# TensorE's program written out in full where it was a loop of five trips

## The chip, the cores and the metric

One core of one Trainium2 chip. The metric is the device time of one execution in microseconds. A core has five engines that each run a program of their own and wait for each other by semaphores: TensorE (PE, with its weight loads as PEld), VectorE (DVE), ScalarE (ACT), GpSimd (POOL) and SyncE (SP), which here only issues transfers. "ACTq" or "PEldq" in a view is the part of an engine that runs branches, register and semaphore instructions.

## The reference

```python
B, M, D = 2048, 32, 16          # 64 outputs a layer, three layers
x0 = embeddings                 # (2048, 32, 16)
xk = x0
for W in (W0, W1, W2):          # (32, 32, 64), (32, 64, 64), (32, 64, 64)
    xk = relu(einsum('bmd,bhd,mhk->bkd', x0, xk, W))
    outs.append(sum(xk, axis=2))
return concatenate(outs, axis=1)          # (2048, 192)
```

Each layer multiplies every pair (m, h) of rows of x0 and xk element by element, weighs the products with W and sums them over m and h. All of it is in 32-bit floats.

## The kernel before

The 2048 x 16 columns (b, d) are cut into 32 pairs of 2 x 512 columns. Sixteen periods (NPERIOD) work on two pairs each. A period has six stages k = 0 to 5 (STAGES): two of layer 0 (k = 0 and 2), two of layer 1 (k = 3 and 4) and two of layer 2 (k = 1 and 5); the one at k = 1 finishes the pair of the period before, so period 0 has no k = 1, and one more stage k = 1 follows after the last period.

In a stage the products x0 * xk are made in chunks of 128 partitions x 2 x 1024 columns. VectorE makes some (line 376) into a ring of three buffers zv, and signals zv_ready; GpSimd makes others (line 314) into a ring of four buffers zp, and signals zp_ready. TensorE multiplies each chunk by weights (line 571) into one of two PSUM accumulators, and signals zv_used or zp_used after each chunk. A stage of layer 0 has three chunks of VectorE, the last of half size (PE_ORDER0); the others have eight chunks, five of VectorE and three of GpSimd (PE_ORDER), beginning with one of VectorE. The trace records two matmuls for each call, so a full chunk is 8 matmuls, a stage of layer 0 is 20, another one 64, a period 296, and three periods 888.

ScalarE takes the relu out of PSUM (line 430, signal act_ready), copies it back as the factor xk for the next stages (lines 445, 474, 487), and VectorE sums it over d (line 342). SyncE loads x0 in turned copies and stores the sums.

The order of the work is written out by hand. Each engine has its own program, and each wait names a count. The class When gives these counts: n(per_period, const) is a plain number where its u is None, and an expression in the loop's variable u where it isn't. Each of TensorE, VectorE, ScalarE and GpSimd runs period 0 with plain numbers, then a loop of five trips (TRIPS) of three periods each (PER_TRIP) with counts in u; SyncE has a loop of four trips of its own. No engine's loop makes it wait for the others.

TensorE's part begins at line 548. stage(w, k) waits for act_ready (line 553), so that the accumulator is free, and ahead of each chunk for zv_ready (line 558) or zp_ready (line 563); the matmuls are at line 571; period(w) runs the six stages; the loop is at line 586. ScalarE's loop is at line 534.

VectorE's first chunk of stage k = 1 goes into the buffer that the first chunk of k = 0 had, and likewise k = 3 after k = 2, since stages of layer 0 have three chunks and the ring three buffers: it waits at line 374 for zv_used.

Of the kernel before, what the change touches and what calls it, by code (L numbers as in the profile page):

```python
# [28 lines left out]
NPERIOD = NPAIR // 2  # L29
PER_TRIP = 3  # L30
TRIPS = (NPERIOD - 1) // PER_TRIP
# [35 lines left out]
def half_of(w, k):  # L67

    return 0 if w.tc == NPERIOD else k % 2


def set_ord(w, k):
    if w.tc == NPERIOD:
        return 3, 0
    return (3, k // 2) if k % 2 == 0 else (3, k // 2 - 1)
# [8 lines left out]
def big_ord(k):  # L84

    return {1: -1, 3: 0, 4: 1, 5: 2}[k]


def vec_ord(tc, k):

    if tc == NPERIOD:
        return -VEC_CH
    return VEC_START[k] - (0 if tc == 0 and k == 0 else 5)
# [33 lines left out]
def build(nc, xt, w0, w0t, w1, w2, out):  # L127
# [7 lines left out]
    with ctx:  # L135
# [411 lines left out]
        @block.tensor  # L547
        def _(pe):
            def stage(w, k):
                layer, dp = STAGES[k]  # L550
                per, c0 = set_ord(w, k)
                if w.u is not None or 3 * w.tc + c0 > 0:
                    pe.wait_ge(act_ready[half_of(w, k)], w.n(per, c0))
                order = PE_ORDER if layer else PE_ORDER0
                for pos, (who, c) in enumerate(order):
                    if who == "v":
                        zo = vec_ord(w.tc, k)
                        pe.wait_ge(zv_ready, w.n(VEC_ALL, zo + c + 1))
                        s, a0 = (VEC_CHUNKS if layer else VEC_CHUNKS0)[c]
                        z = zv[:, (VEC_ALL * w.tc + zo + c) % NZV]  # L560
                    else:
                        o = big_ord(k)
                        pe.wait_ge(zp_ready, w.n(12, POOL_CH * o + c + 1))
                        s, a0 = 1, CH * c
                        z = zp[:, (POOL_CH * (4 * w.tc + o) + c) % NZP]
                    na = CH if layer else min(CH, A0 - a0)
                    for i in range(na):
                        lhsT = w_sb[layer][:, a0 + i, s, :] if layer else w0_sb[:, a0 + i, :]
                        first, end = pos == 0 and i == 0, pos == len(order) - 1 and i == na - 1
                        for blk in range(2):  # L570
                            last = nc.tensor.matmul(acc[half_of(w, k)][K * blk:K * blk + K, :], lhsT,  # L571
                                                    z[:, i, BLK * blk:BLK * blk + BLK], start=first, stop=end)
                    last.then_inc(zv_used if who == "v" else zp_used, 1)

            def period(w):
                for k in range(6):
                    if not (w.tc == 0 and k == 1):
                        if w.tc == 0 and k == 3:
                            pe.wait_ge(w12_landed[1], 16)
                        if w.tc == 0 and k == 5:  # L580
                            pe.wait_ge(w12_landed[2], 16)
                        stage(w, k)

            pe.wait_ge(w0_summed, 1)
            period(When(0))
            with pe.Fori(0, TRIPS) as u:
                for j in range(PER_TRIP):
                    period(When(1 + j, u))
            stage(When(NPERIOD), 1)


# [23 lines left out]
```

## Time and profile before

| | us |
|---|---|
| median of 3 runs | 1056.58 |
| lowest and highest | 1055.75, 1057.59 |
| the profiled execution | 1056.36 |
| its span, first to last instruction | 1054.5 |
| TensorE busy | 1023.5 |
| VectorE busy | 948.3 |
| GpSimd busy | 872.4 |
| ScalarE busy | 775.9 |

The granted TensorE clock was 0.997 of full speed over the span. Times in the rows are microseconds from the start of the span, unless they are marked ns. Busy means that an instruction of the engine was running; ends of matmuls are modelled, so matmuls that follow each other closely show as one piece.

### The profile page before, as it was taken

Reading aid. Unit: us, or ns where it says so; the run is one execution under the profiler, and the core shown is the slowest. Engines: PE = TensorE matmul, PEld = TensorE weight load, DVE = VectorE, ACT = ScalarE, POOL = GpSimd, SP = SyncE. Lnnn points to the kernel's source line nnn. Section 1 sums busy time; section 2 is a strip of 40 time slices with the busy share of each in tenths; the row PEclk is TensorE's granted clock in tenths of the full one; section 3 lists DMA queues with packets and bytes.
Section 4 is the critical chain, followed back from the end, with each engine's and each line's share of the span. In section 5 each row is a group of like instructions: output and inputs, shape, how many; then the busy total and the mean of one; then the engine's idle time right before and its main releaser. Section 6 shows DMA issues by size and latency. Waiting matters only on the chain.

```text
span 1054.5 us, 16347 instructions
## 1 busy us (share of the span) xinstructions
PE 1023.5 (97%) x4736; PEld 340.5 (32%) x4736; DVE 948.3 (90%) x531; ACT 775.9 (74%) x1313; POOL 872.4 (83%) x198
## 2 busy tenths in 40 slices
PE   2799999999999999999999999999999999999998
PEld 0243333333333333333333333333333333333332
DVE  2889899898999999899998998989899898998986
ACT  2786878776787776877878786777877778777782
POOL 0798978969889797878969788797888898789695
PEclk9899999999999999999999999999999999999999
DMA  9979479393874839659286782938859196692500
GB/s 238 250 186 233 111 172 212 73 227 84 201 183 107 196 92 234 139 130 235 69 189 148 178 205 66 232 89 194 191 118 237 39 228 147 151 223 59 126 1 8
DMA packets 67459, 163.51 MB, mean 155 GB/s; under 512 B 27936, under 2 KB 28192, under 8 KB 67360
## 3 DMA queue, kind: packets, MB, share of 16 engines
q1 hardware_dynamic: 66304, 160.49, 65.9%
q10 hardware_dynamic: 1056, 1.84, 0.6%
q8 instruction: 45, 0.74, 0.3%
q14 instruction: 54, 0.44, 0.1%
HBM read 160.69 MB, written 9.96 MB: 162 GB/s over the span
## 4 chain that ended last, share of the span: by engine, by line
PE 89%; issue 3%; DVE 2%; ACT 2%; DMA 2%; SPq 1%; ACTq 0%; DVEq 0%
PE acc L571 89%; DVE zv L376 2%; DMA x0rot<-x_twice 2%; ACT half L445 1%; SPq L200 1%; ACT xk L487 0%; DVE sums L342 0%; DMA x_twice<-xt 0%; SPq L193 0%; ACT act_sb L430 0%; DVEq L374 0%; SPq L213 0%; SPq L226 0%; ACTq L534 0%; DVE rows L348 0%
## 5 line engine op out<-in xcount | busy, mean ns | idle before, releaser
L314 POOL TENSOR_TENSOR zp<-x0rot,half 128x2048 f32<-128x2048 f32 x192 | 871.8, 4571 | 169.8 <-ACT half L445 168.6
L376 DVE TENSOR_TENSOR zv<-x0rot,xk 128x2048 f32<-128x2048 f32 (+1 forms) x416 | 894.0, 2199 | 91.0 <-ACT xk L445 58.3
L571 PE MATMUL acc<-zv,w_sb 128*64 128x512 f32 x3200 | 726.0, 596 | 27.0 <-DVE zv L376 26.2
L571 PEld LDWEIGHTS acc<-zv,w_sb 128*64 128x64 f32 x3200 | 229.1, 137 | 490.9 <-issue 427.2
L571 PE MATMUL acc<-zp,w_sb 128*64 128x512 f32 x1536 | 362.4, 592 | 0.0
L445 ACT COPY xk<-act_sb 32x512 f32<-32x512 f32 x512 | 297.3, 581 | 63.4 <-DVE zv L376 57.2
L445 ACT COPY half<-act_sb 32x512 f32<-32x512 f32 x512 | 315.5, 616 | 18.6 <-issue 11.4
L430 ACT ACTIVATE act_sb<-acc 128x512 f32<-128x512 f32 x96 | 57.3, 597 | 172.7 <-PE acc L571 172.2
L571 PEld LDWEIGHTS acc<-zp,w_sb 128*64 128x64 f32 x1536 | 111.4, 137 | 218.3 <-issue 216.0
L474 ACT COPY xk<-half 128x512 f32<-128x512 f32 x128 | 70.9, 586 | 1.6
L342 DVE TENSOR_REDUCE sums<-act_sb 128x32 f32<-128x512 f32 x96 | 65.1, 678 | 5.2 <-ACT act_sb L430 5.2
L487 ACT COPY xk<-x0rep 128x512 f32<-128x512 f32 x64 | 35.4, 588 | 9.6 <-DMA x0rep<-xt 9.2
L487 ACT ACT_TABLE_LOAD x1 | 1.3, 1283 | 9.3 <-issue 9.3
L334 DVE TENSOR_TENSOR w_sb<-w_sb,w0t_sb 128x320 f32<-128x320 f32 x1 | 0.5, 493 | 7.5 <-DMA w0t_sb<-w0t 7.5
L348 DVE STREAM_TRANSPOSE rows<-sums 128x192 f32<-128x192 f32 (+2 forms) x18 | 6.2, 348 | 0.1
L297 POOL MEMSET w_sb<- 128x64 f32 x1 | 0.2, 151 | 0.3 <-POOLq L609 0.3
L298 POOL MEMSET w0t_sb<- 128x320 f32 x1 | 0.4, 364 | 0.0
L609 POOL MEMSET const-float32-0.0<- 128x1 f32 x1 | 0.1, 98 | 0.2 <-issue 0.2
L609 POOL MEMSET const-bfloat16-1.0<- 128x1 bf16 x1 | 0.1, 102 | 0.0
L609 POOL MEMSET const-uint8-127<- 128x1 uint8 x1 | 0.1, 102 | 0.0
L609 POOL MEMSET const-float32-1.0<- 128x1 f32 x1 | 0.1, 98 | 0.0
## 6 DMA issues: line engine op xcount, KB each, us to landing
x0rot<-x_twice SPq DMA_DIRECT2D x380, 256.0 KB, 7.8
x0rot<-x_twice SPq DMA_DIRECT2D x254, 128.0 KB, 8.4
x0rep<-xt SPq DMA_DIRECT2D x126, 128.0 KB, 3.0
x_twice<-xt SPq DMA_DIRECT2D x64, 128.0 KB, 10.2
out<-rows SPq DMA_DIRECT2D x124, 12.0 KB, 6.6
x0rot<-x_twice ACTq DMA_DIRECT2D x4, 256.0 KB, 6.9
w_sb<-w SPq DMA_DIRECT2D x2, 512.0 KB, 17.1
x0rep<-xt ACTq DMA_DIRECT2D x2, 128.0 KB, 2.8
```

The lines of the kernel that those rows point to most:

```text
L200: eng.dma_start(x0rot[M * q:M * q + M, slot, a0:a0 + na, :], src).then_inc(x_landed[slot][g], 16)
L298: nc.gpsimd.memset(w0t_sb[:], 0.0).then_inc(w0_zeroed, 1)
L314: i = nc.gpsimd.tensor_tensor(zp[:, zi], x0rot[:, slot, CH * c:CH * c + CH, :], half1[:, o % 2, :].unsqueeze(1).to_broadcast([128, CH, PAI ...
L334: nc.vector.tensor_tensor(w0_sb[:], w0_sb[:], w0t_sb[:], ALU.add).then_inc(w0_summed, 1)
L342: nc.vector.tensor_reduce(sums[:, (2 * w.tc + dp) % RING, layer, :], act_sb[:, h, :].rearrange("p (b d) -> p b d", d=D), axis=AX.X, op=ALU ...
L348: nc.vector.transpose(rows[:, at, layers, :], sums[:, at, layers, :]).then_inc(rows_turned, 1)
L376: i = nc.vector.tensor_tensor(zv[:, z % NZV, 0:na], x0rot[:, slot, a:a + na, :], xk[:, :].unsqueeze(1).to_broadcast([128, na, PAIRW]), ALU ...
L430: nc.scalar.activation(act_sb[:, h, :], acc[h][:, :], ACT.Relu).then_inc(act_ready[h], 1)
L445: last = nc.scalar.copy(dst[32 * q:32 * q + 32, BLK * blk:BLK * blk + BLK], act_sb[row:row + 32, parity, :])
L474: last = nc.scalar.copy(xk1[:, BLK * blk:BLK * blk + BLK], half1[:, o % 2, BLK * blk:BLK * blk + BLK])
L487: last = nc.scalar.copy(xk0[k % 2][:, BLK * blk:BLK * blk + BLK], x0rep[:, e, BLK * blk:BLK * blk + BLK])
L571: last = nc.tensor.matmul(acc[half_of(w, k)][K * blk:K * blk + K, :], lhsT, z[:, i, BLK * blk:BLK * blk + BLK], start=first, stop=end)
```

## The change

TensorE's program has no loop any more. All sixteen periods are written out, and each wait's count is a plain number, as it was in period 0. The other engines' programs stay as they are.

```diff
             pe.wait_ge(w0_summed, 1)
-            period(When(0))
-            with pe.Fori(0, TRIPS) as u:
-                for j in range(PER_TRIP):
-                    period(When(1 + j, u))
+            for t in range(NPERIOD):
+                period(When(t))
             stage(When(NPERIOD), 1)
```

## Rows read from the trace of the kernel before

**Rows 1.** The page, busy time, share of the span and count of instructions.

```profile
PE 1023.5 (97%) x4736; PEld 340.5 (32%) x4736; DVE 948.3 (90%) x531; ACT 775.9 (74%) x1313; POOL 872.4 (83%) x198
```

**Rows 2.** The chain that ended last: start us, us, what.

```profile
37.93 0.14 issue
38.06 218.48 PE acc L571 x1016
...
257.05 3.10 issue
...
275.24 172.96 PE acc L571 x804
...
466.68 0.04 issue
466.72 172.96 PE acc L571 x804
...
658.40 172.95 PE acc L571 x804
...
850.07 200.42 PE acc L571 x932
```

**Rows 3.** Windows, TensorE alone: window, length, busy (x), clock, DMA, GB/s.

```profile
79.28:270.08 190.80, 190.80 (x891) 1.00 0.68 157
165.25:179.02 13.77, 13.77 (x66) 1.00 1.04 238
179.02:192.75 13.73, 13.73 (x66) 1.00 0.16 41
```

**Rows 4.** Instructions of line 586, the loop on TensorE: ns min/median/max.

```profile
L586 PEldq COMPARE_BRANCH  x5: 76/4205/4482, 265.9 to 1032.4; - x5
```

**Rows 5.** Timeline of TensorE at the first and third boundary: start us, us, what.

```profile
270.08 4.62 PE L571 MATMUL acc<-zv,w_sb 128*64 128x512 f32 x20
...
651.50 1.89 PE L571 MATMUL acc<-zp,w_sb 128*64 128x512 f32 x8
653.78 5.69 PE L571 MATMUL acc<-zv,w_sb 128*64 128x512 f32 x24 [0.40 <-issue]
```

**Rows 6.** Timeline of VectorE at the first and third boundary.

```profile
269.57 5.61 DVE L376 TENSOR_TENSOR zv<-x0rot,xk 128x2048 f32<-128x2048 f32 x3
...
649.94 2.29 DVE L376 TENSOR_TENSOR zv<-x0rot,xk 128x2048 f32<-128x2048 f32 x1 [1.49 <-ACT xk L487]
...
652.74 5.61 DVE L376 TENSOR_TENSOR zv<-x0rot,xk 128x2048 f32<-128x2048 f32 x3
```

**Rows 7.** Instructions of line 558, TensorE's wait for VectorE's chunks: ns min/median/max.

```profile
L558 PEldq ALU_OP  x385: 32/32/42, 76.7 to 1029.4; - x193
L558 PEldq EVENT_SEMAPHORE  x6: 51/51/51, 15.4 to 1036.2; - x6
```

**Rows 8.** Timeline of weight loads in period 0, first chunk of stage k=3.

```profile
38.03 0.23 PEld L571 LDWEIGHTS acc<-zv,w_sb 128*64 128x64 f32 x4 [1.48 <-issue]
```

**Rows 9.** Timeline of TensorE, the second chunk of two stages.

```profile
39.80 0.63 PE L571 MATMUL acc<-zp,w_sb 128*64 128x512 f32 x2
...
277.00 1.46 PE L571 MATMUL acc<-zp,w_sb 128*64 128x512 f32 x6
```

**Rows 10.** Stage k=3 of period 2, timeline; then line 376's idle time by releaser.

```profile
162.89 2.29 DVE L376 TENSOR_TENSOR zv<-x0rot,xk 128x2048 f32<-128x2048 f32 x1 [0.27 <-PE acc L571]
165.23 0.20 PEld L571 LDWEIGHTS acc<-zv,w_sb 128*64 128x64 f32 x4 [0.70 <-DVE zv L376]
...
  PE acc L571: 11.2, 26
```

**Rows 11.** Stage k=5 of period 3, timeline of VectorE and weight loads.

```profile
253.35 2.29 DVE L376 TENSOR_TENSOR zv<-x0rot,xk 128x2048 f32<-128x2048 f32 x1 [2.11 <-ACT xk L445]
...
255.92 0.14 PEld L571 LDWEIGHTS acc<-zv,w_sb 128*64 128x64 f32 x2 [0.29 <-DVE zv L376]
```

**Rows 12.** The page, one queue of code: packets, MB, share of 16 engines.

```profile
q8 instruction: 45, 0.74, 0.3%
```

## The prediction

> **What bounds the kernel now.** I read the page first. TensorE is busy for 97% of the span [rows 1], and no other engine comes near. Its busy time hides small gaps, because the ends of matmuls are modelled, so I went on to the chain of waits. Between the first weights and the end it is five long pieces of TensorE, each unbroken [rows 2]. Four short detours lie between them. Each detour begins at a loop's back edge: ScalarE stands still for 3.10 us right after its branch, then come its copies, VectorE's first products and TensorE again. From one long piece to the next it is 275.24 to 466.72, to 658.40, to 850.07: 191.48, 191.68 and 191.67 us. The window of the first trip, which has no back edge ahead of it, holds the same 888 matmuls in 190.80 us [rows 3]. So the four back edges cost about 0.7 to 0.9 us each, some 3.3 us together, and the rest is TensorE's own pace.
>
> **What the loop on TensorE costs: nothing that ends anything.** Its branch takes 4205 ns in the median of five, 4482 at most; the 76 ns is the last one, which falls through [rows 4]. That is the largest thing the change removes. But the engine has matmuls queued while the branch stands. In the third boundary the last eight of the trip start at 651.50; at 215 ns each (190.80 us over 888) the next is due at 653.22, and it starts at 653.78, so 4.48 us of branch became 0.56 us of empty array [rows 5]. It is the longest branch, so I bound the others by it: at most 4 x 0.56 = 2.2 us, at least zero.
>
> What is late next? Stage k=1, after the 20 matmuls of stage k=0, needs its first product from VectorE. At the third boundary VectorE begins late because of ScalarE (1.49 us idle, released by line 487), and then runs three chunks without a pause from 652.74 for 5.61 us, to 658.35; TensorE goes on at 658.40. At the first boundary, where TensorE has no gap ahead of stage k=0 (270.08 in [rows 5] is marked with none), VectorE's same three chunks also take 5.61 us [rows 6], and TensorE goes on 0.06 us after they end (275.24 in [rows 2]). VectorE's pace there doesn't depend on how early TensorE did stage k=0. With the branch gone, TensorE finishes stage k=0 sooner and waits that much longer. I take 0. The range from both sides is 0 to -2.2 us, and the cover is VectorE's late run behind ScalarE's own back edge, which stays. Were it gone, the 0.56 us would show.
>
> The Trainium skill ("Runtime: NRT & Kernel Launch", section "Instruction fetch mechanics") says that a taken branch out of the fetched window stalls until code arrives, and that kernels prefer full unrolling for it. The trace agrees with the stall of some 4 us; that the time falls by it is a rival below.
>
> **What the waits become.** This is the term that I expect to see. In the loop, each wait of TensorE has a register instruction ahead of it that works out the value: 385 ALU_OPs of 32 ns on line 558 [rows 7]. The constants drop these. They run beside the array and cost nothing: a matmul occupies it for 215 ns, and the queue stays full. But the first weight load of a stage has two waits, line 553 (act_ready) and line 558 (zv_ready), and it can carry one. In the loop the register instruction in front takes act_ready, which comes early, and the weight load itself sits in the engine's queue with zv_ready. Where the values are constants there is no register instruction, and the trace has an EVENT_SEMAPHORE of 51 ns on line 558 in its place: 6 of them, for the five stages of period 0 and the one after the loop [rows 7]. So there the sequencer waits for zv_ready, and the weight load is issued only after it. The weight load at 38.03 confirms it: its idle time is put down to issue, not to VectorE [rows 8]. The change writes every period as period 0 is written, so it adds 15 x 6 = 90 such waits.
>
> Price of one: with the constant, VectorE's product ends at 37.93 and the matmul starts 0.14 us later; in the loop the same step is 0.04 us (466.68) [rows 2]. That is 0.10 us later. Some of it comes back in the next weight loads: with the constant the second group of eight starts 1.74 us after the first (38.06 to 39.80), in the loop 1.76 us (275.24 to 277.00) [rows 9]. Net 0.08 us.
>
> Where does it show? Only where TensorE already waits for the product. That is so at stages k=1 and k=3, by a handshake: VectorE has three buffers, and its first chunk for k=1 (k=3) reuses that of the first chunk of k=0 (k=2). At 162.89 VectorE starts as TensorE frees it, ends at 165.18, and TensorE's weight load goes at 165.23, after 0.70 us idle for VectorE [rows 10]. TensorE is just on time there; the stage behind it takes 13.77 us where the next of the same size takes 13.73 [rows 3]. So no slack is left to swallow 0.08 us. And since TensorE's own earlier matmul releases VectorE, each delay is passed on and never made up. VectorE waits for TensorE 26 times in the whole run [rows 10]: two stages in each of 15 periods, less the four k=1 stages at back edges, where VectorE is late by ScalarE and TensorE waits just the same. That makes 30 places.
>
> At k=0, 2, 4 and 5 there is room. The tightest is k=5: the product ends at 255.64 and the weight load isn't due before 255.92 [rows 11], 0.28 us, against the 0.05 us by which the constant is later in issuing (0.10 us from product to weight load, 37.93 to 38.03, against 165.18 to 165.23). That is the cover; these 60 waits I cost at nothing.
>
> **Sum.** 30 x 0.08 = 2.4 us. The program in memory grows, but what TensorE executes doesn't; its code comes through a queue that moved 45 packets in 0.3% of the DMA time [rows 12], 0.003 x 16 x 1054.5 / 45 = 1.1 us each. At worst one of them holds up ScalarE's own code in one of its four stalls: 0 to 1.1 us each, and I take 0, since none of them waits there now for all I can see. The profiled execution took 1056.36 us (span 1054.5): 1056.4 + 2.4 = **1058.8 us**. That execution lies 0.2 us below the median of 1056.58. Bounds of the term: 0.04 us a place, if the next weight loads give back more than I see, is 1.2 us (1057.6); 0.14 us, the whole lag, is 4.2 us (1060.6). I take 0.08, since both rows that it comes from show the same step of this kernel.
>
> **Rivals.**
>
> No change: 1056.4 us. The handshake might have slack below what the records resolve, or the waits might be laid out in the constants as in the loop, with act_ready in front. Against it: all 6 constant stages have the EVENT_SEMAPHORE on line 558. For it: the whole effect is 0.2%, and ScalarE's stall varies a little from boundary to boundary.
>
> Faster: the array's gaps at the back edges come back. It decides if VectorE's first chunk for k=1 waits for TensorE's stage k=0 at the boundary. Then up to 2.2 us return: 1054.2 us. If ScalarE's stall went too, 3.3 us: 1053.1. Against: VectorE's unpaused 5.61 us in both cases. The rule of the Trainium skill named above, read as every stalled branch being paid in full, would be four branches of about 4.2 us, 16.8 us, and 1039.6; the unbroken pieces between detours leave no room for that.
>
> Slower still: the sequencer's wait empties the engine's queue at every stage, and not the 30 alone but all 90 cost 0.08 us: 7.2 us, 1063.6. It decides where the lag passes the 0.28 us of k=5. Against: period 0's last stages have these waits, and TensorE's piece from 38.06 holds them unbroken. The Trainium skill ("Perfetto Trace Analysis", the timelines of sequencer-only and of Tensor Engine instructions) has the first kind wait in the sequencer, which fetches nothing meanwhile, and the second in the queue; by it each of the 90 is exposed to this.
>
> **How the numbers follow.** Forecast 0.70, no change 0.17, faster 0.06, slower still 0.07. A measurement can tell about 0.2% here, 2.1 us, so the line is at 1058.7, and my forecast stands nearly on it. Of its 0.70 I put 0.50 above the line, since the weight load's lag alone grows by 0.05 and the boundary stages show 0.10, and 0.20 within. So slower 0.50 + 0.07 = 0.57, same 0.20 + 0.17 = 0.37, faster 0.06. The forecast's own range is 1057.6 to 1060.6. To hold 8 in 10 it must take in the no-change case, with the runs' scatter below it: 1056.2 to 1060.6.
>
> **What would show it.** In the changed profile: no branch and no ALU_OP on TensorE, 96 EVENT_SEMAPHOREs on line 558. Stage k=1 and k=3: the first matmul 0.14 us after VectorE's product, its weight load put down to issue, and the stage 0.08 us longer; a period without back edge some 0.16 us longer. The array's gap ahead of stage k=0 at the boundaries gone, and the wait behind it longer by as much. ScalarE's 3 us stall still in the chain. It would be wrong if the long pieces of TensorE keep their 172.96 us, or if the detours between them shrink.

## The result, and the profile after

The changed kernel takes 1057.86 us in the median of 18 runs (1056.91 to 1059.86), the kernel before 1056.07 us beside it (1053.77 to 1057.59, 18 runs). The ratio is 1.0020, with a 95% interval of 1.0013 to 1.0027: 2.1 us slower, between 1.4 and 2.9 us. I had forecast 2.4 us.

The trace of the changed kernel has no branch and no register instruction on TensorE any more, and all its waits for VectorE that stand apart are of one kind. Instructions of line 558, ns min/median/max, as in [rows 7]:

```profile
L558 PEldq EVENT_SEMAPHORE  x96: 51/51/51, 15.0 to 1036.8; - x96
```

The chain that ended last, to set beside [rows 2]: start us, us, what.

```profile
36.83 0.12 issue
36.95 218.95 PE acc L571 x1016
...
256.41 2.90 issue
...
274.35 0.14 issue
274.48 173.35 PE acc L571 x804
...
448.33 2.89 issue
...
466.25 0.14 issue
466.39 173.34 PE acc L571 x804
...
640.23 3.02 issue
...
658.28 0.14 issue
658.41 173.35 PE acc L571 x804
...
832.26 2.87 issue
...
850.16 0.14 issue
850.30 200.82 PE acc L571 x932
```

Two things are to be seen. The step from VectorE's product to the matmul is 0.14 us at each back edge, where it was 0.04. And each long piece is longer, though it holds the same matmuls: 173.35 for 172.96 us. Such a piece holds five of the stages k=1 and k=3 in its inside, so one costs 0.39 / 5 = 0.078 us. (A whole period without a back edge, from its first matmul to that of the next, takes 63.75 us in the mean where it took 63.60, for two such stages.) Over all five pieces it is 939.81 against 937.77 us, 2.04 us for 26 such stages.

The detours between the pieces are shorter, not longer. They took 18.70, 18.52, 18.72 and 18.72 us before (275.24 less 256.54, the end of the piece from 38.06, and so on), and take 18.58, 18.56, 18.68 and 18.54 now: 0.30 us less together, although each has 0.08 us more of the wait in it. What shortens them is ScalarE's stall at its branch, which took 11.68 us over the four, and 12.33 before. Less the stall, the detours are 62.68 us after 62.33: longer by 0.35 us, about four times the 0.08. The first stall of before stands in [rows 2]; the other three, from its chain:

```profile
448.69 2.95 issue
...
640.17 3.14 issue
...
831.85 3.14 issue
```

So the profiled executions differ by 2.04 - 0.30 = 1.74 us from the first long piece on. The changed kernel's also began that piece 1.1 us sooner (36.95 for 38.06), which is why its span is only 0.7 us longer (1055.2 for 1054.5). The same start came at 36.42 us in another execution of the same kernel, so I take it for scatter.

Inside a piece, stage k=3 of period 2, which answers to [rows 10]: timeline of VectorE and of the weight loads.

```profile
162.01 2.29 DVE L376 TENSOR_TENSOR zv<-x0rot,xk 128x2048 f32<-128x2048 f32 x1 [0.36 <-PE acc L571]
...
164.42 0.23 PEld L571 LDWEIGHTS acc<-zv,w_sb 128*64 128x64 f32 x4 [0.75 <-issue]
```

VectorE's product ends at 164.30, and the weight load goes 0.12 us later, where it was 0.05. Its idle time is put down to issue: it was not yet there to wait. VectorE still starts when TensorE frees the buffer, so nothing makes the delay up.

At the third back edge the array's gap is gone, to set beside [rows 5 and 6]: timeline of TensorE, then of VectorE.

```profile
651.54 1.91 PE L571 MATMUL acc<-zp,w_sb 128*64 128x512 f32 x8
653.25 4.54 PE L571 MATMUL acc<-zv,w_sb 128*64 128x512 f32 x20
658.41 1.94 PE L571 MATMUL acc<-zv,w_sb 128*64 128x512 f32 x8 [0.62 <-DVE zv L376]
```

```profile
652.66 5.61 DVE L376 TENSOR_TENSOR zv<-x0rot,xk 128x2048 f32<-128x2048 f32 x3
```

The 20 matmuls of stage k=0 start 1.71 us after the last eight of the trip did, so without a pause, where there had been 0.56 us of gap. TensorE then waits for VectorE's same 5.61 us. What the branch cost has become waiting.

### The profile page after: what moved, and what is told of

It reads as the page before. It is cut to its first block, busy times and chain, and to the rows that moved or that the text cites. A ratio compares the mean times of both kernels' runs of the same rounds, so it can differ in the third digit from the quotient of the medians.

```text
span 1055.2 us, 15806 instructions
## 1 busy us (share of the span) xinstructions
PE 1026.3 (97%) x4736; PEld 404.3 (38%) x4736; DVE 948.1 (90%) x531; ACT 776.0 (74%) x1313; POOL 870.4 (82%) x198
## 4 chain that ended last, share of the span: by engine, by line
PE 89%; issue 3%; DVE 2%; ACT 2%; DMA 2%; SPq 1%; ACTq 0%; DVEq 0%
PE acc L571 89%; DVE zv L376 2%; DMA x0rot<-x_twice 2%; ACT half L445 1%; SPq L200 1%; ACT xk L487 0%; DMA x_twice<-xt 0%; DVE sums L342 0%; SPq L193 0%; ACT act_sb L430 0%; SPq L213 0%; DVEq L374 0%; SPq L226 0%; ACTq L534 0%; DVE rows L348 0%
## 5 line engine op out<-in xcount | busy, mean ns | idle before, releaser
L571 PE MATMUL acc<-zv,w_sb 128*64 128x512 f32 x3200 | 734.6, 597 | 24.8 <-DVE zv L376 24.7
L571 PEld LDWEIGHTS acc<-zv,w_sb 128*64 128x64 f32 x3200 | 271.6, 138 | 449.0 <-issue 425.4
L571 PE MATMUL acc<-zp,w_sb 128*64 128x512 f32 x1536 | 367.8, 592 | 0.0
L571 PEld LDWEIGHTS acc<-zp,w_sb 128*64 128x64 f32 x1536 | 132.7, 137 | 197.0 <-issue 191.3
```

## The experiments

Each was timed against the kernel before on the same chip.

**The changed kernel again.** No edit.

> The changed kernel once more, to see how its time and profile vary. Theory (the 30 handshake stages each cost 0.08 us more, since the sequencer holds zv_ready ahead of the weight load): TensorE's three pieces between ScalarE's stalls are 173.35 us again, and the time is 1 to 3 us over the kernel before. Rival (scatter between programs, or ScalarE's stall): the pieces vary, or the difference is gone.

Ratio 1.0026 (1.0016 to 1.0035), pieces of 173.35, 173.34 and 173.34 us. The pieces repeat to 0.01 us, the stalls of ScalarE don't (2.96, 2.87, 3.09, 2.92 us).

**The two waits in the other order, written out.** Which of two waits the weight load carries depends on which is given first.

```diff
-                if w.u is not None or 3 * w.tc + c0 > 0:
-                    pe.wait_ge(act_ready[half_of(w, k)], w.n(per, c0))
                 order = PE_ORDER if layer else PE_ORDER0
...
                         pe.wait_ge(zv_ready, w.n(VEC_ALL, zo + c + 1))
+                        if pos == 0 and (w.u is not None or 3 * w.tc + c0 > 0):
+                            pe.wait_ge(act_ready[half_of(w, k)], w.n(per, c0))
```

> TensorE written out with constants, but in each stage the wait for zv_ready is given ahead of the one for act_ready, so that the weight load carries zv_ready and the EVENT_SEMAPHORE ahead of it act_ready. Theory: the pieces go back to 172.96 us and the time to that of the kernel before (within 0.1%, 1 us); the array's gap ahead of stage k=0 at the back edges stays away and the wait behind it takes it up. Rival (constants or the longer program themselves cost): the time stays 2 us over the kernel before. Rival (TensorE's stalled branches did cost): it is 1 to 2 us under it.

Ratio 1.0002 (0.9993 to 1.0010). Its chain:

```profile
36.99 218.47 PE acc L571 x1016
...
273.94 172.95 PE acc L571 x804
...
465.34 172.95 PE acc L571 x804
```

The pieces are those of [rows 2] to 0.01 us. The program is as long as the changed one and has no loop. So the loss is the place of the wait, and not the constants or the length; and four branches of some 4 us less give nothing that the timing can see. The instruction ahead of the weight load is now the wait for act_ready, which this edit puts at line 558:

```profile
L558 PEldq EVENT_SEMAPHORE  x94: 51/51/3529, 22.0 to 1030.6; - x94
```

**The loop kept, zv_ready held in the sequencer at k=1 and k=3.** The new instruction adds to a semaphore of its own, pe_passed, that nobody waits for; its declaration is left out here.

```diff
                         pe.wait_ge(zv_ready, w.n(VEC_ALL, zo + c + 1))
+                        if pos == 0 and k in (1, 3) and w.u is not None:
+                            pe.sem_inc(pe_passed, 1)
```

> The kernel before with its loop, and in stages k=1 and k=3 of the loop's periods (30 places) the sequencer holds zv_ready by an instruction of its own ahead of the first weight load. Theory: 30 x 0.08 = 2.4 us slower, pieces of 173.35 us, with no change of the loop. Rival (the loss is of the written-out program): no difference.

Ratio 1.0029 (1.0017 to 1.0041). The added instructions are 30, and the first two pieces have the changed kernel's length: instructions of the added line, then the chain.

```profile
L561 PEldq EVENT_SEMAPHORE  x30: 51/51/51, 82.8 to 996.8; - x30
```

```profile
37.32 218.96 PE acc L574 x1016
...
275.02 173.35 PE acc L574 x804
```

The loss is there without the change. At the last two back edges this chain doesn't pass through ScalarE but through TensorE's own stage k=0, after gaps of 0.28 and 0.60 us: what covered TensorE's branch there had run out. The ratio of 1.0029 may hold a little of that beside the 30 waits.

**The same at k=0, 2, 4 and 5**, with `k in (0, 2, 4, 5)` for the condition.

> The same extra instruction in the loop, but in stages k=0, 2, 4 and 5 (60 places), where 0.28 us or more of room was seen. Theory: nothing, 172.96 us pieces and the time of the kernel before within 0.1%. Rival (each wait held in the sequencer costs, wherever it is): 60 x 0.08 = 4.8 us slower.

Ratio 1.0000 (0.9990 to 1.0009), with twice as many of the instructions.

```profile
274.75 172.95 PE acc L574 x804
...
466.37 172.96 PE acc L574 x804
```

A wait held in the sequencer costs nothing where the product is early (0.28 us or more here). The thirty places are the whole of it.

**The handshake loosened, first try.** The half-size chunk of the layer-0 stages comes first, so TensorE frees the buffer for the next stage's first product 0.86 us sooner.

```diff
-VEC_CHUNKS0 = [(0, 0), (0, 2), (0, 4)]
+VEC_CHUNKS0 = [(0, 0), (0, 1), (0, 3)]
...
-                    na = CH if layer else min(CH, A0 - a)
+                    na = CH if layer else (CH if a else 1)
```

The last pair of lines is VectorE's; TensorE's part has the same with a0 for a.

> The changed kernel, with the half-size chunk of the layer-0 stages first instead of last (sizes 1, 2, 2 for 2, 2, 1), so that TensorE frees the buffer for the next stage's first product 0.86 us sooner. Theory (the handshake is what exposes the wait): the product comes before it is due by 0.2 us or more, the 30 places cost nothing in either kind of wait, so the pieces are 172.8 us or less and the time is 1 us or more under the kernel before. Rival (the wait costs by itself): 2 us over it still.

A miss: 1.0018 (1.0009 to 1.0027), as slow as the changed kernel. But its pieces were 172.76 us, as expected. The loss sits ahead of them, in period 0: timeline of TensorE.

```profile
29.74 1.98 PE L571 MATMUL acc<-zv,w_sb 128*64 128x512 f32 x4 [4.34 <-DVE zv L376]
34.68 5.67 PE L571 MATMUL acc<-zv,w_sb 128*64 128x512 f32 x18 [2.97 <-DVE zv L376]
```

Stage k=2 of period 0 waits 2.97 us for its second product, while the data is still being loaded, where in the changed kernel TensorE stood for 0.51 us between these chunks. With the half-size chunk first, two products of full size are left to make once the data is there, and not a full one and a half one, so the first product of k=3 comes 1.1 us later. The first long piece ended at 257.96 us, the changed kernel's at 255.90. So the edit lost 2 us at the start of the program in this trace, most of what it saved later.

A part of the loss is TensorE's clock. After these waits the granted clock was still at the lower of its two levels (1.2 GHz, 0.5 of full speed) where that of the second try below had risen to 2.4 GHz. Window, length, busy (x), clock, DMA, GB/s, of this run and then of the second try:

```profile
34.00:38.00 4.00, 3.32 (x8) 0.51 1.04 245
34.00:38.00 4.00, 3.07 (x14) 1.00 1.03 245
```

The first matmul of k=3 came at 39.76 us, 0.73 us after its product, where 0.15 us is usual in period 0: about 0.6 us went to the slow matmuls ahead of it, and the rest of the 2 us to the later product.

**Second try**: the new order in periods 1 to 15 only (the same two edits, with the old values where `w.u is None and w.tc == 0`).

> The changed kernel again with the half-size chunk first, but in periods 1 to 15 only; period 0 keeps its order, in which the profile of the first try began 2 us later. Theory (the wait in the sequencer costs only through the handshake): the start is that of the changed kernel, periods take 63.52 us, and the time is 0.5 to 1.5 us under the kernel before, 3 us under the changed one. Rival (the first try's 1.8 us over before were the wait itself): still 2 us over.

Ratio 0.9989 (0.9980 to 0.9998), 1.2 us faster than the kernel before, though it has the changed kernel's 96 waits. Its chain:

```profile
37.73 218.25 PE acc L583 x1016
...
274.55 172.76 PE acc L583 x804
```

Inside the pieces the waits in the bad place cost nothing once the product comes early: a period without a back edge takes 63.52 us here, and the same with the waits in the good place (the fastest version below). Only the four stages k=1 at the back edges still wait with the 0.14 us. And the 0.04 us a stage that the handshake had cost before are gone as well: (172.96 - 172.76) / 5. (The page's busy time of the weight loads tells nothing of this: it is 340.5 us before, 404.3 in the changed kernel, and 407.0 here, where the time is the best of the three.)

**ScalarE's loop written out, TensorE's kept.** Here the cover of TensorE's branch is taken away.

```diff
-            period(When(0))
-            with act.Fori(0, TRIPS) as u:
-                for j in range(PER_TRIP):
-                    period(When(1 + j, u))
+            for t in range(NPERIOD):
+                period(When(t))
```

> The kernel before, with ScalarE's loop written out and TensorE's kept. Theory (at the back edges the path runs through ScalarE's stall): the four detours shrink, up to 3.3 us of 0.7 to 0.9 us each come back, but now TensorE's own gap ahead of stage k=0 (0 to 0.56 us) stands uncovered, so 2 to 3.3 us faster; if ScalarE's waits also change places, less. Rival (ScalarE's stall is hidden): no difference.

Ratio 0.9997 (0.9988 to 1.0006). The 2 to 3.3 us that I expected are not there. ScalarE's stall is, as meant, no longer on the path; TensorE's branch has taken its place. Instructions of the loop's line, then TensorE at the third boundary:

```profile
L584 PEldq COMPARE_BRANCH  x5: 76/4562/4781, 266.8 to 1032.9; - x5
```

```profile
652.20 1.89 PE L569 MATMUL acc<-zp,w_sb 128*64 128x512 f32 x8
654.78 2.80 PE L569 MATMUL acc<-zv,w_sb 128*64 128x512 f32 x12 [0.70 <-DVE zv L376]
```

The array stands for 654.78 - 652.20 - 1.72 = 0.86 us; at the four boundaries it was 0.57, 0.70, 0.86 and 0.64, 2.8 us together. (The row names VectorE as the releaser, but its product had been ready for 3.5 us, and TensorE's sequencer stood in its branch from 649.74 to 654.52.) I had said that 0 to 0.56 us would stand uncovered. The branch took 0.36 us longer in the median than in [rows 4]; why isn't settled. That length accounts for the gaps: the four branches took 4.49, 4.62, 4.78 and 4.56 us, each 3.92 us more than its gap, and in the kernel before it is 4.48 less 0.56, the same 3.92 us. So much the queued matmuls cover, and what a branch takes above it the array stands.

Behind it VectorE now waits for TensorE at the boundary, which it didn't while ScalarE made it late ([rows 6]):

```profile
656.76 2.29 DVE L376 TENSOR_TENSOR zv<-x0rot,xk 128x2048 f32<-128x2048 f32 x1 [1.52 <-PE acc L569]
```

From the first long piece to the end TensorE took 1011.98 us, 1012.43 before: 0.45 us of the 3.3 came back, the rest is the 2.8 us of gaps.

**Both written out, TensorE with zv_ready on the weight load**, timed twice.

> TensorE and ScalarE both written out, TensorE with zv_ready on the weight load. Theory: all of the 3.3 us at the four back edges comes back, the array's gap too: 3.3 us faster than before, and faster than with ScalarE alone by the gaps, up to 1.2 us. Rival (TensorE's branch never costs): the same as with ScalarE alone.

> The version with both written out and zv_ready on the weight load once more, beside the others on the same chip. Theory: 3.3 us under the kernel before from the back edges (its first timing gave 1.9, between 0.9 and 2.8). Rival (something at the start takes back 1 us of it): 2 us again, with the first stage k=3 starting later than 38 us.

Ratios 0.9982 (0.9973 to 0.9991) and 0.9969 (0.9957 to 0.9981): 1.9 and 3.3 us faster. The second profile's chain has one piece from the first weights to the end:

```profile
37.84 1009.00 PE acc L569 x4696
```

The first profile had the same 1009.00 us, from 38.54. Before, pieces and detours took 38.06 to 1050.49, 1012.43 us: 3.4 us more. So the trace has the 3.3 us of the back edges back, within 0.1 us; the first timing gave less, and its later start (0.7 us between these two profiles) is part of that at most.

**Both written out, TensorE's waits as in the changed kernel.**

> TensorE and ScalarE written out, with TensorE's waits in the order of the changed kernel. Theory: the time of both_out plus 30 x 0.08 = 2.4 us, periods of 63.75 us, so about the time of the kernel before or 0.5 us over it. Rival (the sites overlap with what else was at the back edges): nearer to both_out.

Ratio 0.9992 (0.9983 to 1.0001).

```profile
36.10 1011.45 PE acc L569 x4696
```

1011.45 - 1009.00 = 2.45 us, for 30 places 0.082 us each. With one piece from end to end this is the cleanest measure of the term. (Period 0 and the last stage have their waits exchanged too, but none of those in this piece is held up by the handshake.)

**Both written out, good order of waits, half-size chunk first from period 1 on.**

> The same with the half-size chunk first in periods 1 to 15. Theory: another 15 x 0.07 = 1.1 us, so 4 us or so under the kernel before (0.996) and the best of all. Rival: no better than both_out.

Ratio 0.9959 (0.9945 to 0.9972), median 1051.0 us: 4.3 us faster than the kernel before, and the best of all in the median, though from five runs only; its interval overlaps that of the second timing of the version without the chunks' new order.

```profile
36.55 1007.92 PE acc L581 x4696
```

That is 1.08 us less than 1009.00, as the 1.1 us expected. The same with the new order in period 0 too had come first, and lost it again at the start:

> The same with the half-size chunk first. Theory: another 30 x 0.04 = 1.2 us, so 4 to 5 us (0.4%) faster than before, and the best of all. Rival: the chunks' new order costs VectorE or TensorE at another place, and it is slower than without.

Ratio 0.9984 (0.9975 to 0.9993), no better than both written out: the rival. Its stage k=3 of period 0 began at 41.17 us, where it was 36.55 with the new order from period 1 on; the granted clock was 0.50 from 36 to 38 us, as in the other first try.

## Why the prediction was right

**The waits.** The term of 30 x 0.08 = 2.4 us was right in each factor. The price was 0.078 us inside the changed kernel's pieces and 0.082 between the two one-piece programs, and it is made up as I had it: from the start of k=0 or k=2 to that of the next stage it is 4.39 us for 4.29, 0.10 us later, and the stage behind takes 13.76 for 13.77 us, so 0.02 us comes back. The places were k=1 and k=3: 30 waits there made the whole loss with the loop kept, 60 elsewhere made none. Its cause was the wait's place: exchanging two waits took it away, with the program as long and as free of loops. That it passes on through the handshake was shown from the other side, since an earlier product hid the same waits.

One sign that I had named for being wrong did come: the detours between the pieces shrank, by 0.30 us. It was a bad sign to name, since ScalarE's stall, 0.65 us shorter over the four, is a part of them and varies between executions: 11.68 and 11.84 us in two of the changed kernel, 11.90 us with the loop kept and 60 instructions more. Without the stall they grew by 0.35 us.

**The branch.** 0 us was right while ScalarE stalls at its own back edge. I named that cover, and put 0.56 us on its absence. With the cover gone it was 0.57 to 0.86 us a boundary: right mechanism, too small a size, since I took the branch to be as long as in the trace before. The 3.92 us that the queued matmuls cover were the same. The expectation for ScalarE alone failed on this size: 2 to 3.3 us were to come back, and none could be measured in the time (0.45 us in the trace). The 0 us also had less room than I saw: with the loop kept and 30 waits added, the cover had run out at two of the four boundaries.

**Code fetching.** I took 0. ScalarE's stalls in the written-out programs are no longer than before (2.87 to 3.09 us against 2.95 to 3.14), so no collision showed. Nor did more code come: the queue of [rows 12] moved 37 packets in the changed kernel, where it had moved 45. I can't say that the small difference of the stalls is more than scatter: the kernel with its loop and the 60 extra instructions had 2.88 to 3.09.

**The rivals.** "No change" would have had 172.96 us pieces. "Slower still" fell with the 60 waits. "Faster" had its point of decision right: while ScalarE stalls, VectorE's three chunks took 5.61 us with TensorE's gap and without it, and with that stall gone VectorE did wait for TensorE, 1.52 us. The Trainium skill's rule ("Runtime: NRT & Kernel Launch", "Instruction fetch mechanics") has a taken branch stall when its target is out of the fetched window, and says that kernels prefer full unrolling for it. The stalls of both engines agree with the first (3.58 to 4.48 us and 2.95 to 3.14 us in the kernel before). A saving came only from the two loops together: about 3.3 us for stalls of 12.3 us on ScalarE and 16.5 us on TensorE, since queued matmuls hide most of TensorE's, and the stall of one engine what is left of the other's.

**The numbers.** The forecast stood nearly on the line between slower and same, and so does the measurement: 1.0020 and 1.0026 in two timings. The size was forecast to 0.3 us, 2.4 for 2.1. I started from the profiled execution of 1056.4 us where the median over 18 runs is 1056.07: that is 0.3 of the 0.9 us between 1058.8 and 1057.86, and the difference of the medians, 1.8 us for my 2.4, is the rest.

## What to carry to other kernels

Before a loop is written out, look at what it does to the waits: where an instruction has two and can carry one, the wait that comes last should be on the queued instruction and the early one in the sequencer, and the order in which they are written may decide it. (It did with plain numbers; exchanging the two inside the loop was not tried.) A delay of 0.08 us mattered only where a product was just in time, and there it counted every time; ask which buffer ties the two engines, and whether a smaller first chunk breaks the tie. Two stalls at the same place can hide each other: removing either alone showed nothing here (1.0002 and 0.9997), and only removing both told what they cost.

## What was unexpected of the hardware

A branch of TensorE back to the start of a trip took between 3.58 and 4.78 us over the profiles of the kernel before and of that with ScalarE's loop alone written out, and that of ScalarE left the engine still for 2.87 to 3.14 us (the kernel before and the changed one); both vary from one boundary to the next in the same execution. The start of the first long piece varied from 36.1 to 39.0 us between executions whose first period's code on TensorE and VectorE is the same, more than the whole effect studied. The pieces of the trace repeat to 0.01 us, so that one trace shows what took many timed runs to tell from scatter.
